# Six of eight spectrum blocks turned by VectorE squares and DMA instead of TensorE transposes

**Profiler page.** One profiled execution on the slowest core, in us unless ns is written; L12 is line 12 of the kernel. 1 busy time (PEld: TensorE's weight loads), 2 busy tenths in 40 slices (PEclk: granted clock), 3 DMA queues, 4 the chain that ended last, 5 costly groups with the idle time before them and its releaser, 6 DMA issues.

```text
span 371.7 us, 4356 instructions
## 1 busy us (share of the span) xinstructions
PE 362.5 (98%) x1616; PEld 297.4 (80%) x1616; DVE 330.8 (89%) x316; ACT 271.0 (73%) x222; POOL 0.7 (0%) x6
## 2 busy tenths in 40 slices
PE   8899999999999999999999999999999999999993
PEld 6687788878888888888888888888888888888882
DVE  4898889899889987999989998999999899998973
ACT  4887778787688767889977777767767767667641
POOL 0000000000000000000000000000000000000000
PEclk9999999999999999999999999999999999999997
DMA  7999999999999999999999999999999999999700
GB/s 251 415 410 410 423 421 407 425 421 421 419 423 419 421 421 421 413 380 427 420 420 403 416 351 397 402 331 428 353 419 413 362 423 361 424 345 397 314 2 28
DMA packets 23637, 140.82 MB, mean 379 GB/s; under 512 B 2880, under 2 KB 3392, under 8 KB 8768
## 3 DMA queue, kind: packets, MB, share of 16 engines
q1 hardware_dynamic: 23616, 140.54, 94.2%
HBM read 138.43 MB, written 2.10 MB: 378 GB/s over the span
## 4 chain that ended last, share of the span: by engine, by line
PE 87%; DMA 7%; SPq 2%; DVE 1%; ACT 1%; issue 1%; ACTq 0%
PE ps_acc L479 28%; PE ps_acc L490 28%; PE ps_acc L482 28%; DMA raw<-in_a_wide 7%; PE ps_turn L458 2%; SPq L213 2%; DVE a_lo L319 1%; ACT a_hi L241 1%; SPq L183 0%; DVE stat L356 0%; DVE x_lo L311 0%; ACT rows L275 0%; PE ps_turn L467 0%; DVE sums L351 0%; ACTq L39 0%
## 5 line engine op out<-in xcount | busy, mean ns | idle before, releaser
L319 DVE TENSOR_TENSOR a_lo<-raw,a_hi 128x2048 fp32r<-128x2048 f32 (+2 forms) x162 | 293.7, 1839 | 29.5 <-ACT a_hi L241 27.5
L241 ACT ACTIVATE a_hi<-raw 128x2048 fp32r<-128x2048 f32 (+2 forms) x162 | 250.2, 1559 | 72.0 <-PE ps_acc L482 42.2
L479 PE MATMUL ps_acc<-a_hi,x_hi 128*128 128x512 f32 x256 | 101.3, 396 | 2.5 <-ACT a_hi L241 2.4
L479 PE MATMUL ps_acc<-a_hi,y_hi 128*128 128x512 f32 x256 | 100.4, 392 | 0.0
L482 PE MATMUL ps_acc<-a_hi,x_lo 128*128 128x512 f32 x256 | 100.1, 391 | 0.0
L482 PE MATMUL ps_acc<-a_hi,y_lo 128*128 128x512 f32 x256 | 99.7, 389 | 0.0
L490 PE MATMUL ps_acc<-a_lo,x_hi 128*128 128x512 f32 x256 | 69.1, 390 | 0.0
L490 PE MATMUL ps_acc<-a_lo,y_hi 128*128 128x512 f32 x256 | 68.5, 389 | 0.0
L479 PEld LDWEIGHTS ps_acc<-a_hi,x_hi 128*128 128x128 f32 x256 | 48.2, 188 | 15.0 <-issue 3.2
L490 PEld LDWEIGHTS ps_acc<-a_lo,x_hi 128*128 128x128 f32 x256 | 47.8, 188 | 10.7 <-DVE a_lo L319 0.7
L490 PEld LDWEIGHTS ps_acc<-a_lo,y_hi 128*128 128x128 f32 x256 | 48.1, 188 | 10.1
(11 more groups left out here) (27 smaller groups left out, 35.5 us busy)
## 6 DMA issues: line engine op xcount, KB each, us to landing
raw<-in_a_rows SPq DMA_DIRECT2D x64, 1024.0 KB, 8.7
raw<-in_a_wide SPq DMA_DIRECT2D x36, 1024.0 KB, 12.1
raw<-in_a_cols SPq DMA_DIRECT2D x16, 1024.0 KB, 10.1
raw<-in_a_wide SPq DMA_DIRECT2D x22, 512.0 KB, 12.4
x_raw<-in_x_turned SPq DMA_DIRECT2D x4, 512.0 KB, 10.4
out<-rows SPq DMA_DIRECT2D x7, 256.0 KB, 8.3
raw<-in_a_wide SPq DMA_DIRECT2D x4, 256.0 KB, 3.6
x_raw<-in_x SPq DMA_DIRECT2D x2, 512.0 KB, 12.7
```

Of the source, the lines that this page charges most:

```text
L241: nc.scalar.activation(a_hi[:, u % SPLIT, span(u, h)], raw[:, u % RAW, span(u, h)], ACT.Copy)\
L319: nc.vector.tensor_tensor(a_lo[:, u % SPLIT, span(u, h)], raw[:, u % RAW, span(u, h)], a_hi[:, u % SPLIT, span(u, h)].bitcast(F32), ALU.su ...
L479: nc.tensor.matmul(acc, side_hi[:, tile], part, start=k == 0, stop=False)
```

**Starting point.**

| | before |
|---|---|
| median of the timed runs | 374.09 us (373.59 to 374.4) |
| profiled execution, its own time | 373.44 us |
| its span | 371.7 us |
| TensorE busy | 362.5 us (98%) |
| VectorE busy | 330.8 us (89%) |
| ScalarE busy | 271.0 us (73%) |
| DMA | 140.82 MB, mean 379 GB/s |

**Task.**

```python
def _L0_gnn_ref(x, evals, evecs, t):
    t_eff = jnp.clip(t[0], 1e-08, None)
    x_spec = jnp.einsum('nk,nc->kc', evecs, x)
    coefs = jnp.exp(-evals * t_eff)[:, None]
    out = jnp.einsum('nk,kc->nc', evecs, coefs * x_spec)
    return out
x = _layernorm(x + _L0_gnn_ref(x, L0_gnn_evals, adj, L0_gnn_t), axis=-1)
```

**Modification.** For the first six blocks, VectorE transposes the 512 columns of a PSUM bank in squares of 32 by 32 into sums. GpSimd writes sums to a scratch tensor in DRAM, waits until that has landed, and loads it back with four DMAs of 32 partitions each, which put every square's rows on the right partitions. ScalarE scales the block into y_full, in four instructions, and rounds that into y_hi; VectorE subtracts to get y_lo. ScalarE does so four units after the squares. The rows of adj for the second pass and evals are permuted on the host to match. The four loads of x_turned, which came at units 60 to 63, now come at units 70, 86, 102 and 118.

```diff
@@ -30,11 +30,13 @@
 WARM = 8
 HALF = W // 2
 X_PARTS = 4
+MOVED = 6
+Q = 32
 EPS = 1e-5
 T_MIN = 1e-8
 
 
-def build(nc, x, x_turned, a_wide, a_cols, a_rows, evals, t, out):
+def build(nc, x, x_turned, a_wide, a_cols, a_rows, evals, t, spectra, out):
     ctx = ExitStack()
     with ctx:
         def sb(name, shape, dt=F32):
@@ -66,6 +68,8 @@
+        spec = sb("spec", [P, 2, W])
+        y_full = sb("y_full", [P, 2, W])
@@ -88,6 +92,10 @@
+        squares_ready = sem("squares_ready")
+        spectra_written = [sem(f"spectra_written{i}") for i in range(2)]
+        spec_loaded = [sem(f"spec_loaded{i}") for i in range(2)]
+        y_full_ready = sem("y_full_ready")
@@ -169,7 +177,13 @@
 
         def turned_after(b):
 
-            return HEAD + 2 * b if b <= WIDE else (b + 1) * PER_BLOCK
+            if b < MOVED:
+                return HEAD + 2 * b
+            return PHASE - 2 if b == MOVED else (b + 1) * PER_BLOCK
+
+        def turns(b):
+
+            return b - MOVED + 1
 
         def due(u, lag):
 
@@ -213,8 +227,8 @@
                     sp.dma_start(raw[:, u % RAW, cols(u, h)], source(u, h)).then_inc(raw_loaded[u % RAW][h], 16)
                 for n in x_due(1) if u == 0 else x_due(u + 2):
                     load_x(n)
-                if u >= PHASE - T and u < PHASE - T + X_PARTS:
-                    load_x_turned(u - PHASE + T)
+                if u >= PHASE + RAW and (u - PHASE - RAW) % (2 * PER_BLOCK) == 0 and u < PHASE + RAW + X_PARTS * 2 * PER_BLOCK:
+                    load_x_turned((u - PHASE - RAW) // (2 * PER_BLOCK))
                 if u == 20:
                     sp.dma_start(coef[:], evals).then_inc(evals_loaded, 16)
                     sp.dma_start(t_col[:], t.rearrange("(a b) -> a b", a=1).to_broadcast([P, 1]))\
@@ -244,13 +258,28 @@
             def take_sums(b):
 
                 act.wait_ge(lo_used, last_unit(b) + 1)
+                act.wait_ge(spectra_written[b % 2], 16 * MOVED // 2)
+                nc.scalar.activation(sums[:, b % 2], ps_acc[:, bank(b)], ACT.Copy).then_inc(sums_ready, 1)
+
+            def round_moved_y(b):
+
+                act.wait_ge(spec_loaded[b % 2], 16 * T * (b // 2 + 1))
+                if b == 0:
+                    act.wait_ge(coef_ready, 1)
                 if b >= 2:
-                    act.wait_ge(turned, b - 1)
-                nc.scalar.activation(sums[:, b % 2], ps_acc[:, bank(b)], ACT.Copy).then_inc(sums_ready, 1)
+                    act.wait_ge(y_lo_ready, b - 1)
+                by_tile = spec[:, b % 2].rearrange("p (q m c) -> p m q c", m=T, c=Q)
+                for m in range(T):
+                    k = b * T + m
+                    y = nc.scalar.activation(y_full[:, b % 2, m * C:(m + 1) * C].rearrange("p (q c) -> p q c", c=Q),
+                                             by_tile[:, m], ACT.Copy, scale=coef[:, k:k + 1])
+                y.then_inc(y_full_ready, 1)
+                act.wait_ge(y_full_ready, b + 1)
+                nc.scalar.activation(y_hi[:, b * W:(b + 1) * W], y_full[:, b % 2], ACT.Copy).then_inc(y_hi_ready, 1)
 
             def round_y(b):
 
-                act.wait_ge(turned, b + 1)
+                act.wait_ge(turned, turns(b))
                 act.wait_ge(coef_ready, 1)
                 for m in range(T):
                     k = b * T + m
@@ -279,10 +308,13 @@
             round_x(0)
             for u in range(UNITS):
                 for b in due(u, SPLIT - 1):
-                    if b < BLOCKS:
+                    if MOVED <= b < BLOCKS:
                         take_sums(b)
+                for b in due(u, 2 * SPLIT):
+                    if b < MOVED:
+                        round_moved_y(b)
                 for b in due(u, SPLIT):
-                    if b < BLOCKS:
+                    if MOVED <= b < BLOCKS:
                         round_y(b)
                 for b in due(u, SPLIT + 1):
                     if b >= BLOCKS:
@@ -304,6 +336,21 @@
             nc.gpsimd.affine_select(out=ident[:], in_=ident[:], compare_op=ALU.not_equal, fill=1.0, base=0,
                                     pattern=[[-1, P]], channel_multiplier=1).then_inc(identity_ready, 1)
 
+            def move_squares(b):
+
+                pool.wait_ge(squares_ready, b + 1)
+                nc.gpsimd.dma_start(spectra[b], sums[:, b % 2]).then_inc(spectra_written[b % 2], 16)
+                pool.wait_ge(spectra_written[b % 2], 16 * (b // 2 + 1))
+                if b >= 2:
+                    pool.wait_ge(y_full_ready, b - 1)
+                by_quarter = spectra[b].rearrange("(q k) (a e) -> a k q e", k=Q, e=C)
+                for a in range(T):
+                    nc.gpsimd.dma_start(spec[a * Q:(a + 1) * Q, b % 2].rearrange("k (q e) -> k q e", e=C), by_quarter[a])\
+                        .then_inc(spec_loaded[b % 2], 16)
+
+            for b in range(MOVED):
+                move_squares(b)
+
         @block.vector
         def _(dve):
             def low_x(n):
@@ -320,6 +367,20 @@
                                             a_hi[:, u % SPLIT, span(u, h)].bitcast(F32), ALU.subtract)\
                         .then_inc(lo_ready, 1)
 
+            def turn_squares(b):
+
+                dve.wait_ge(lo_used, HEAD)
+                if b >= 2:
+                    dve.wait_ge(spectra_written[b % 2], 16 * (b // 2))
+                nc.vector.transpose(sums[:, b % 2], ps_acc[:, b]).then_inc(squares_ready, 1)
+
+            def low_moved_y(b):
+
+                dve.wait_ge(y_hi_ready, b + 1)
+                part = slice(b * W, (b + 1) * W)
+                nc.vector.tensor_tensor(y_lo[:, part], y_full[:, b % 2], y_hi[:, part].bitcast(F32), ALU.subtract)\
+                    .then_inc(y_lo_ready, 1)
+
             def low_y(b):
 
                 dve.wait_ge(y_hi_ready, b + 1)
@@ -335,9 +396,9 @@
 
                 b = BLOCKS + g
                 dve.wait_ge(lo_used, last_unit(b) + 1)
-                dve.wait_ge(turned, b - 1)
-                if g == 0:
-                    dve.wait_ge(x_turned_loaded, 16 * X_PARTS)
+                dve.wait_ge(turned, turns(b - 2))
+                if g % 2 == 0:
+                    dve.wait_ge(x_turned_loaded, 16 * (g // 2 + 1))
                 nc.vector.tensor_tensor(sums[:, b % 2], ps_acc[:, bank(b)], x_raw[:, g * W:(g + 1) * W], ALU.add)\
                     .then_inc(added, 1)
 
...
@@ -429,11 +490,16 @@
                 for b in due(u, SPLIT - 1):
                     if b >= BLOCKS:
                         add_x(b - BLOCKS)
+                    elif b < MOVED:
+                        turn_squares(b)
+                for b in due(u, 2 * SPLIT):
+                    if b < MOVED:
+                        low_moved_y(b)
                 for b in due(u, SPLIT):
-                    if b < BLOCKS:
+                    if b >= BLOCKS:
+                        row_stats(b - BLOCKS)
+                    elif b >= MOVED:
                         low_y(b)
-                    else:
-                        row_stats(b - BLOCKS)
                 for b in due(u, SPLIT + 1):
                     if b >= BLOCKS:
                         norm_rows(b - BLOCKS)
@@ -447,10 +513,10 @@
             def turn(b):
 
                 if b < BLOCKS:
-                    pe.wait_ge(sums_ready, b + 1)
+                    pe.wait_ge(sums_ready, turns(b))
                 else:
                     pe.wait_ge(added, b - BLOCKS + 1)
-                if 1 <= b <= BLOCKS:
+                if MOVED < b <= BLOCKS:
                     pe.wait_ge(y_lo_ready, b)
                 elif b > BLOCKS:
                     pe.wait_ge(normed, b - BLOCKS)
@@ -504,8 +570,10 @@
                 b, q = u // PER_BLOCK, u % PER_BLOCK
                 if q == 0 and b >= BLOCKS + 2:
                     pe.wait_ge(added, b - BLOCKS - 1)
-                elif q == 0 and b > WIDE:
-                    pe.wait_ge(sums_ready, b - 1 if b >= BLOCKS else 1)
+                elif q == 0 and b >= BLOCKS:
+                    pe.wait_ge(sums_ready, turns(b - 2))
+                elif q == 0 and b == BLOCKS - 1:
+                    pe.wait_ge(squares_ready, 1)
                 if u < HEAD:
                     pe.wait_ge(x_hi_ready, x_piece(head(u, T - 1)[0]) + 1)
                 if b == BLOCKS:
@@ -523,7 +591,8 @@
             for u in range(UNITS):
                 unit(u)
                 for b in due(u, 0):
-                    turn(b)
+                    if b >= MOVED:
+                        turn(b)
             last_turn()
 
 
@@ -535,6 +604,9 @@
     adj = np.asarray(inputs["adj"])
     x = np.asarray(inputs["x"])
     evals = np.asarray(inputs["L0_gnn_evals"])
+
+    order = np.arange(N).reshape(BLOCKS, T, T, Q)
+    order = np.concatenate([order[:MOVED].transpose(0, 2, 1, 3).ravel(), order[MOVED:].ravel()])
 
     def tiles(a):
         a = a.reshape(PER_BLOCK, T, P, BLOCKS, W).transpose(3, 0, 2, 1, 4)
@@ -550,8 +622,8 @@
         "x_turned": np.ascontiguousarray(x.T),
         "a_wide": np.concatenate(wide),
```

(11 more changed lines are left out.)

**Outcome.** Run time went up by 4.4%.

The change made the kernel slower: 390.17 us (median of six runs, 388.72 to 392.83) against 374.13 us, a ratio of 1.0443 (95% interval 1.0426 to 1.046), or 16.0 us. The profiled execution took 390.23 us, with a span of 388.4 us.

What follows compares the result with a forecast made beforehand. TensorE was taken as the bound in the first pass's tail: 374.1 us less 2.9 for transposes, plus 0.5 for VectorE, 0.5 for traffic and 4.3 for the round trip, gave 376.5 us, range 370.8 to 388.

Steps and rivals of the forecast that it cites:

- TensorE is the bound before the change: In the first pass's tail, TensorE sets the pace: plain units end 2.73 us apart, those with four transposes 3.20 us.
- the transposes of six blocks cost 2.9 us: First pass's tail: each turned block costs 0.48 us of TensorE; removing six frees 2.9 us, all the change can bring.
- VectorE takes back 0.5 us: First pass's tail: added VectorE work, where it already idles only 0.31 us, may take back about 0.5 us.
- my own terms: VectorE per block: loses 1.12 us of y_lo work, gets a transpose and a subtraction of about 0.6 us each.
- slack in the six raw buffers absorbs the traffic up to 0.5 us: First pass's tail: buffer slack absorbs most of 3.1 MB scratch traffic, 7.5 us of DMA time; 0.5 us allowed.
- The 5 us of the x_turned loads: 2.1 MB of loads, 5 us of DMA time, move to the second pass, set against the scratch traffic.
- The 2 us of slack: Stream of adj: landing 10.1 us plus about 4.2 us of work, where six buffers give 16.4 us.
- the round trip is the largest risk: GpSimd sends five transfers per block with a wait between; at about 6.5 us a block, TensorE stands about 4 us.
- The sum: Whole kernel: 374.1 - 2.9 + 0.5 (VectorE) + 0.5 (traffic) + 4.3 (round trip) = 376.5 us.
- at 8.5 us for a block: Slow case of GpSimd's round trip: at this pace the kernel would take over 386 us.
- the first block is in time: ScalarE's use comes four units, about 11 us, after VectorE's squares; only later blocks fall behind, the sixth some 5 us.
- TensorE loses only the time in which it stands still: Round trip's cost to TensorE: about 4 us of standing still for the late sixth block, no clock term.

**Why the prediction missed.**

The main cause of the 16 us by which the kernel became slower is the round trip of the six blocks through DRAM, which GpSimd sends one step after another and for which ScalarE waits in its order. GpSimd takes 8.55 us for a block where blocks come every 5.44 us, and the first block needs 16.5 us from VectorE's squares to ScalarE's use, where 8.6 us were at hand. ScalarE stood still for 20.9 us for it and TensorE, behind it, for 11.7 us. The kernel as changed took 390.17 us; with the transfers taken out and all other work kept, it took 371.27 us. With the waits kept but only an eighth of the bytes moved it took 382.96 us; with all the bytes moved but nobody waiting, 378.81 us. So of the 18.9 us that the transfers cost, 11.7 us come almost without the bytes, from latency. The rest comes with the bytes, in the changed kernel through longer landings and a slower clock, since no engine waited there for adj. The two parts of that rest were not taken apart. Nor did a run give y more time while GpSimd kept sending everything, so how the latency part divides between the first block and GpSimd's pace is open.

- That TensorE is the bound before the change, and that the transposes of six blocks cost 2.9 us by the spacing of its units: borne out. With the transfers out, the gain was 2.5 us, with an interval from 2.1 to 3.2 us.
- That VectorE takes back 0.5 us: the size fits, but it had no working. I put VectorE at 5.9 us for two units against TensorE's 5.45, which would be 2.7 us over six blocks, and my own terms add up to 5.8 us. With the transfers out its squares came every 5.60 us (158.55 to 164.15) against TensorE's 5.44, each squares instruction 0.71 us and each subtraction 0.65 us for my 0.6, and TensorE never stood still from 150 to 210 us. Whether VectorE took anything back lies within the noise of 2.5 against 2.9 us.
- That slack in the six raw buffers absorbs the traffic up to 0.5 us: wrong as a price. With all the bytes moved and nobody waiting for them, they cost 7.5 us. I took 7.5 us of DMA time for them, at 420 GB/s; by the share of their queue it was 9.1 us in that run and 10.1 us in the changed kernel, so the small pieces did cost more. The 5 us of the x_turned loads moved to the second pass, which I set against them, did not cover them: ScalarE waited 11.4 us for the rows of adj. What moving those loads gave by itself was not measured. The 2 us of slack that I read from one landing and six buffers were soon used up.
- That the round trip is the largest risk, by GpSimd's row of five transfers with a wait between: right, and it was the outcome. The step that failed is its size. The sum had 4.3 us for the round trip and 0.5 us for its traffic, and the transfers cost 18.9 us. I put the block at 6.5 us with no row behind it, and it was 8.55 us. I also wrote that at 8.5 us for a block the time would be over 386 us, and that case came; but that sentence counted neither the lateness of the first block nor the clock, so its nearness to 390 us is in part luck. I said that no row prices the trip, but the page of before has one that comes near: the stores of the result, 256 KB as well, landed 8.3 us after their issue, in the queue of the stream itself. The write of a block took 6.0 us to land, a load 5.2 us.

```profile
out<-rows SPq DMA_DIRECT2D x7, 256.0 KB, 8.3
```

- That the first block is in time, which the sum took for granted: wrong. I counted four units, 11 us, from VectorE's squares to ScalarE's use of the block. ScalarE is ahead of VectorE: it had begun the first of these four units at 140.17 us, before the squares at 141.61 us, so 8.6 us were left, and the trip took 16.5 us. Of ScalarE's 20.9 us of standstill 7.87 us are this first wait.
- That TensorE loses only the time in which it stands still, as the sum had it: wrong. After its 4.61 us standstill matmuls started 0.427 us apart (162.51 to 164.64 for five) and not 0.227, with a granted clock of 0.50. By the mean granted clock of 0.91, an estimate of what was lost in this way from 150 to 210 us is 5 us. (The text ahead of the prediction also has the turns one step late: TensorE's stand after units 48, 50 and so on, and only ScalarE's copies before unit 50; no number hangs on it.)

The Trainium skill, "DMA: Bandwidth & Descriptors", section "Anatomy of one DMA — SWDGE (gpsimd) path", gives for a transfer sent by GpSimd a fixed part of about 2.0 us, most of it for the completion, and the bytes at 436 GB/s besides; by that an estimate for the 256 KB write is 2.6 us. The median here was 6.0 us, and the measurement decides. With an eighth of the bytes landings were still 3.4 to 5.9 us, which agrees with it in that the part that does not go with the bytes is the larger. That the stream of adj beside them is what makes the landings so long was not tested by a run; the stores of the result point to it, as those beside the stream, 256 KB each, landed in 8.9 us, and the last two, 128 KB each, after the stream had ended, in 1.8 us. Of transposing a 128 x 128 tile the Trainium skill, "VectorE: DVE Perf Modes", section "Rules for kernel authors", says that TensorE should do it where the result may be in PSUM. The runs agree: with four transposes for 0.48 us of TensorE a block the kernel took 374.13 us, and the best way round that gave the whole result 380.05 us (writes sent by ScalarE, y made two units later).

**What to carry to other kernels.**

Before work is moved to a DMA round trip, count how many of its steps one engine must send in order, and what each costs to land beside the streams already running; compare that with the pace at which the work comes, and count the first trip separately. An engine that works in order passes its wait on to everything behind it, also to the next trip's start. When an experiment takes away a wait, look in its trace for the next one in the same ring of buffers, and let no "it's absorbed" pass without a run: here latency hid the price of the bytes, as ScalarE never waited for adj in that stretch of the changed kernel and waited 13.6 us for it once nobody waited for the transfers.

**What the runs showed of the hardware.**

- After TensorE's standstill of 4.61 us the granted clock was 0.50, which is 1.2 GHz, until about 165 us. It was lower after a shorter standstill too (1.99 us, with 0.66 from 178 to 180 us and 0.74 from 180 to 184 us), while with an eighth of the bytes, and standstills up to 2.2 us, it stayed at 1.00. What decides between these was not settled. The Trainium skill, "TensorE: Matmul & The Clock Gate", section "Part 1: The HAM clock gate", gives 426.7 ns from start to start for 512 columns at 1.2 GHz; the 427 ns here agree.
- An eighth of the bytes hardly shortened the landings: the median of loads and writes together was 4.8 us against 5.3 us with all of them (lowest 3.4 and 3.2 us).
- The landing of a 256 KB write sent by GpSimd was longer where the DMA engines moved more beside it: 6.0 us in the changed kernel (312 GB/s from 150 to 210 us), 7.4 us with y made from x_raw (367 GB/s), 8.7 us with nobody waiting (376 GB/s). Sent by ScalarE's queue it took 7.1 us, and 9.2 us with y two units later (302 and 366 GB/s). These are medians of six in one profiled execution each.
- GpSimd sends a load in 0.55 us whether it has 64 KB or 8 KB. A write took it 0.56 us with 256 KB in whole rows and 0.75 us with 32 KB in four pieces a row.
